# A vision tower's first attention on eight cores: residual and bias products behind the values, other PSUM banks for the transposes, and the second inverse ahead of the last values

## The chip, the cores and the metric

The kernel runs on one Trainium2 chip, on all 8 cores at once. The batch of 16 images is split over the cores, two images each, and no core waits for another: every core runs the same program on its own images. Cores 0 to 3 are one die, cores 4 to 7 the other. The metric is the device time of one launch in microseconds (us), taken from the slowest core. Engines are named as in the profile: PE is TensorE, DVE VectorE, ACT ScalarE, POOL GpSimd.

## The reference

A tokenizer (a patch convolution mixed with a wavelet branch, then separable convolutions) makes 49 tokens of 192 channels from an image; two class tokens are put ahead, so an image has T = 51 tokens. Four layers follow, each a mixer and a feed-forward part with a residual around both: an RWKV mixer with a dense feed-forward part, a first attention with a top-1 mixture of eight experts, a second attention (12 heads of 64) with soft routing over experts, and a causal third attention with a top-2 mixture. The change is in the first attention:

```
H = 8; hd = C // H; g = hd // 3; scale = hd ** (-0.5)
q, k, v = qkv[0], qkv[1], qkv[2]
q3, q4, q5 = q[..., :g], q[..., g:2 * g], q[..., 2 * g:]      # k and v likewise
x3 = merge(_attn(q4, concat[k3, k4], concat[v3, v4], scale))
x4 = merge(_attn(q5, concat[k3, k5], concat[v3, v5], scale))
x5 = merge(_attn(q5, concat[k4, k5], concat[v4, v5], scale))
out = concatenate([x3, x4, x5], axis=2)
return out @ w_proj.T + b_proj
...
h = h + _L1_attn_ref(_layernorm(h, axis=-1), L1_attn_w_qkv, L1_attn_w_proj, L1_attn_b_proj)
```

Each head is cut into thirds of 8 channels. Three attentions of 8 heads over doubled keys are computed, 24 softmaxes per image in all. All of it is float32. The last line is what the moved products compute: the residual `h` and the bias `b_proj` are added to the projection.

## The kernel before

The two images of a core are padded to 64 rows each, so that tokens lie on 128 partitions (`NX` = 128) and most tensors of a layer are one tile. The program is written out by hand, engine by engine, with semaphores. There is no scheduler: what stands first in a function runs first on its engine. PSUM has 8 banks, and a bank is used again once the engine that reads it has counted up a semaphore. TensorE holds its place with dummy products where it would be idle: `stay_warm` (L180 to L183) issues n bf16 products of 128x512 on a tile that nobody reads, and the table `WARM` says how many at each place.

The first attention is `attn_pe`, `attn_act` and `attn_dve` with `c.tag == "a1"`. On TensorE:

1. Queries and keys (L759) go to banks 0 (queries), 1 and 2 (keys). ACT and DVE copy them out.
2. The scores: four groups in banks 4 to 7 (L774, L775). Their operands are slices of 8 channels, so 8 rows by 64 columns of weights.
3. The values (L784): 4 products of 128x192, float32, into bank 3. Each float32 product stands as two MATMUL records in the profile. Then 4 dummy products (`WARM["softmax"]["a1"]` = 4).
4. `turn_pair(g)`: the exponentials of the g-th attention are transposed by TensorE (L795), 4 transposes to a turn, two turns to a pair, 24 in all. Turn t writes bank `TURN_BANKS[t]` = 0, 1, 4, 5, 0, 1. A turn into a bank that held scores needs all three subtractions of DVE done (`arg` 3); turns 4 and 5 need the copy of turn 0 and 1 (`turn_ev`). ACT copies each turn out (L922).
5. `weigh_pair(g)`: the transposed exponentials weigh the values (L805), 32 products of 32x64 into bank 2, 3 or 6.
6. `inverse_turned`: the reciprocals of the softmax sums, spread out by DVE (L998), are transposed as well (L849), 4 for attentions 0 and 1 in bank 7, then 2 for attention 2 in bank 4. ACT copies them out (L926), and DVE multiplies the weighed values by them into `ht` (L1003), counting up `o_ev` three times.
7. `residual_pe` (L551, L553): products with the identity put `h` and the bias row into bank 5, and `project_pe` (L559) adds the projection, 6 products of 128x192 (12 records). Products 0, 2 and 4 wait for `o_ev` 1, 2 and 3.

ACT's order is: values out (L961, 4 copies), three exponentials (L919), six turns out (L922), two inverses out (L926). DVE's is: maxima, three subtractions with two instructions each (L990), three times sum, reciprocal and spread (L996 to L998), three products (L1003). DVE's next work, the statistics of the following normalization (L476), waits for `proj_mm`, the end of the projection.

Of the kernel before, what the change touches and what calls it, by code (L numbers as in the profile page):

```python
# [31 lines left out]
D = 192  # L32
# [64 lines left out]
def vit_tower(nc, a, out):  # L97
    ctx = ExitStack()
    with ctx:
# [374 lines left out]

        def statistics_dve(v, x):
            dve_chain.link(v.bn_stats(stats[:, :], x))  # L476
            v.bn_aggr(mv[:, :], stats[:, :]).then_inc(S["ln_stat"], 1)  # L477

        def normalize_dve(v, n):
            link = dve_chain.link  # L480
            x = h[:, :]
            if n - 1 in PROJECTIONS:
                v.wait_ge(S["proj_mm"], PROJECTIONS.index(n - 1) + 1)
                x = ps[:, 5, 0:D]
            statistics_dve(v, x)
            if n - 1 in PROJECTIONS:
                v.tensor_copy(h[:, :], x).then_inc(S["resid"], 1)
                v.wait_ge(S["ln_stat"], n + 2)
                v.wait_ge(S["resid"], n)
            v.wait_ge(S["ln_std"], n + 2)  # L490
            link(v.reciprocal(rstd[:, :], std[:, :]))
            if n == SOFT:
                link(v.tensor_scalar(rstd[:, :], rstd[:, :], live[:, 1:2], None, ALU.mult))
            for half in range(2):
                if n not in PACKED:
                    cols = slice(half * DH, half * DH + DH)
                    out, x = xn[:, cols], h[:, cols]
                elif half == 0:
                    out, x = xn[:, 0:128], h[:, 0:128]
                else:  # L500
                    out = xn[:, 128:256].rearrange("p (a n) -> p a n", a=2)
                    x = h[:, 128:D].unsqueeze(1).to_broadcast([128, 2, 64])
                v.tensor_scalar(out, x, mv[:, 0:1], rstd[:, :], ALU.subtract, ALU.mult).then_inc(S["ln_xn"], 1)
# [45 lines left out]
        def residual_pe(pe, bias=None):  # L549

            pe.matmul(ps[:, 5, 0:D], ident[:, :], h[:, :], start=True, stop=False)  # L551
            if bias is not None:
                pe.matmul(ps[:, 5, 0:D], ident[:, :], row(bias), start=False, stop=False)  # L553

        def project_pe(pe, chunks, arrived=lambda chunk: None):

            for c, (lhs, w) in enumerate(chunks):
                arrived(c)
                m = pe.matmul(ps[:, 5, 0:D], lhs, w, start=False, stop=c == len(chunks) - 1)  # L559
# [142 lines left out]
        class Attn:  # L702


            def __init__(self, n, tag, groups, per, rows, nq, nk, nch, vw, units, scale, wo, fill):
# [37 lines left out]
                self.k_banks = [self.q_banks[-1] + 1 + i // 4 for i in range(nk * nch)]  # L743
                self.v_bank = [(6, 0), (7, 0)] if tag == "a2" else [(3, 0), (3, vw)]
# [4 lines left out]
        def attn_pe(pe, c):  # L749
# [35 lines left out]
            m.then_inc(c.sems["v_mm"], 1)  # L785
            stay_warm(pe, WARM["softmax"][c.tag], 2)


            def turn(t):
                if t == 2:  # L790
# [3 lines left out]
                for i in range(c.per_turn):  # L794
                    m = pe.transpose(ps[:, TURN_BANKS[t], 128 * i:128 * i + 128],  # L795
# [40 lines left out]
            if c.tag == "a1":  # L836
# [9 lines left out]
                def inverse_turned(bank, first, n):  # L846
                    pe.wait_ge(c.sems["inverse"], (first + n) // 2)
                    for i in range(n):
# [10 lines left out]
                inverse_turned(*INVERSES[0])  # L859
                weigh_pair(2)  # L860
                inverse_turned(*INVERSES[1])
                residual_pe(pe, "l1_b")
# [12 lines left out]
            if c.tag == "a1":  # L875
                project_pe(pe, [(ht[:, k, :], c.w_o[:, k, :]) for k in range(6)],
                           lambda k: pe.wait_ge(c.sems["o_ev"], k // 2 + 1))
# [12 lines left out]
        TURN_BANKS = [0, 1, 4, 5, 0, 1]  # L890
        INVERSES = [(7, 0, 4), (4, 4, 2)]
# [46 lines left out]
        def turned_out(eng, c, copy):  # L938

            turns = 0  # L940
            for u0 in range(0, c.units, c.fill):
                for u in range(u0, u0 + c.fill, 4):
                    nu = min(4, u0 + c.fill - u)
                    eng.wait_ge(c.sems["turn_mm"], turns + 1)
                    copy(c.pt[:, u:u + nu, :].rearrange("p u t -> p (u t)"), ps[:, TURN_BANKS[turns], 0:128 * nu])\
# [917 lines left out]
```

## Time and profile before

Three runs of the kernel gave 248.31, 247.91 and 250.64 us, so a median of 248.31 us. The profiled execution took 249.21 us; the span of its slowest core, core 6, is 247.4 us, which leaves 1.8 us around the span.

| core 6, profiled execution | value |
|---|---|
| PE busy | 231.7 us, 94% of the span |
| PE weight loads busy | 179.7 us, 73% |
| DVE busy | 121.1 us, 49% |
| ACT busy | 99.5 us, 40% |
| POOL busy | 57.4 us, 23% |
| chain that ended last | PE 75%, DVE 13%, ACT 3%, DMA 3%, issue 2% |
| dummy products (L183) | 175 MATMULs, 46.8 us busy, 395 ns mean |

Spans of the cores run from 243.4 us (core 3) to 247.4 us (core 6). PE's busy share counts dummy products, so it does not say that TensorE has no room: the chain of waits does. In the page's 40 slices the granted TensorE clock, in tenths of full speed, is below 9 in two slices alone, the eleventh and the twelfth (`PEclk` 7 and 5, about 62 to 74 us of the span). The first attention lies there.

### The profile page before, as it was taken

Reading aid. Unit: us, or ns where it says so; the run is one execution under the profiler, and the core shown is the slowest. Engines: PE = TensorE matmul, PEld = TensorE weight load, DVE = VectorE, ACT = ScalarE, POOL = GpSimd, SP = SyncE. Lnnn points to the kernel's source line nnn. Section 1 sums busy time; section 2 is a strip of 40 time slices with the busy share of each in tenths; the row PEclk is TensorE's granted clock in tenths of the full one; section 3 lists DMA queues with packets and bytes.
Section 4 is the critical chain, followed back from the end, with each engine's and each line's share of the span. In section 5 each row is a group of like instructions: output and inputs, shape, how many; then the busy total and the mean of one; then the engine's idle time right before and its main releaser. Section 6 shows DMA issues by size and latency. Waiting matters only on the chain.

```text
span 247.4 us, 4630 instructions; the slowest of 8 cores (243.4 to 247.4 us)
## 1 busy us (share of the span) xinstructions
PE 231.7 (94%) x1851; PEld 179.7 (73%) x1867; DVE 121.1 (49%) x339; ACT 99.5 (40%) x195; POOL 57.4 (23%) x76
## 2 busy tenths in 40 slices
PE   7998899799989999999999998889999899899994
PEld 3786657388868799999595756785967557669993
DVE  2858758612782531312416349796153343454632
ACT  3633245173086520102425357785244222572112
POOL 5998912600000400069000006270000010000000
PEclk9999999999759999999999999999999999999998
DMA  6999999995000595599896094000000000000000
GB/s 135 262 255 232 241 380 310 340 323 213 3 0 3 133 249 131 137 269 268 222 267 185 1 265 164 3 0 0 3 0 3 0 3 0 3 0 3 0 3 13
DMA packets 9766, 31.03 MB, mean 125 GB/s; under 512 B 1792, under 2 KB 3116, under 8 KB 9520
## 3 DMA queue, kind: packets, MB, share of 16 engines
q1 hardware_dynamic: 9600, 30.14, 43.5%
q10 hardware_dynamic: 144, 0.59, 0.7%
q8 instruction: 15, 0.25, 0.4%
q14 instruction: 7, 0.06, 0.1%
HBM read 30.64 MB, written 0.08 MB: 124 GB/s over the span
## 4 chain that ended last, share of the span: by engine, by line
PE 75%; DVE 13%; ACT 3%; DMA 3%; issue 2%; SPq 1%; DVEq 0%; ACTq 0%
PE ps L1099 9%; PE ps L1119 9%; PE ps L183 7%; PE ps L1104 6%; PE ps L759 5%; PE ps L1328 5%; PE ps L1348 4%; DMA early<-in_pl_w 3%; PE ps L784 3%; PE ps L559 2%; PE ps L1317 2%; PE ps L795 2%; DVE early L402 2%; PE ps L1318 2%; PE ps L1285 1%
## 5 line engine op out<-in xcount | busy, mean ns | idle before, releaser
L183 PE MATMUL ps<-idle 128*128 128x512 bf16 x175 | 46.8, 395 | 2.5 <-POOL idle L1638 1.3
L183 PEld LDWEIGHTS ps<-idle 128*128 128x128 bf16 x191 | 19.3, 103 | 18.4 <-issue 3.2
L178 ACT ACT_TABLE_LOAD x21 | 26.9, 1283 | 1.1 <-PEq L1854 0.7
L1132 ACT ACTIVATE early<-ps 128x408 f32<-128x408 f32 (+2 forms) x18 | 7.6, 423 | 41.7 <-PE ps L1104 41.6
L1191 DVE TENSOR_TENSOR ht<-early,ps 128x408 f32<-128x408 f32 (+2 forms) x18 | 8.5, 471 | 30.9 <-ACT early L1132 30.1
L1099 PE MATMUL ps<-xm,big_w 128*128 128x102 f32 (+1 forms) x192 | 22.5, 267 | 0.0
L1099 PEld LDWEIGHTS ps<-xm,big_w 128*128 128x128 f32 (+1 forms) x192 | 22.0, 182 | 0.1
L1119 PE MATMUL ps<-big_w,ht 128*128 128x192 f32 (+1 forms) x96 | 19.7, 343 | 0.0
L1408 POOL CAST soft_w_high<-big_w 97x1536 fp32r<-97x1536 f32 x4 | 5.8, 1462 | 59.3 <-PE ps L1306 37.7
L1119 PEld LDWEIGHTS ps<-big_w,ht 128*128 128x128 f32 (+1 forms) x96 | 15.2, 189 | 1.8 <-DVE ht L1191 0.3
L384 POOL TENSOR_SCALAR early<-ident,vec 96x96 f32<-96x96 f32 x27 | 14.3, 549 | 2.1 <-DMA ident<-in_ident 2.1
L1410 POOL TENSOR_TENSOR soft_w_low<-big_w,soft_w_high 97x1536 fp32r<-97x1536 f32 x4 | 14.5, 3614 | 0.3
L1104 PE MATMUL ps<-xm,big_w 64*128 64x102 f32 (+1 forms) x192 | 13.9, 277 | 0.0
L759 PEld LDWEIGHTS ps<-xt_store,attn_w 96*128 96x128 f32 x112 | 12.7, 192 | 1.3 <-DVE xt_store L527 1.3
L759 PE MATMUL ps<-xt_store,attn_w 96*128 96x102 f32 (+1 forms) x112 | 13.2, 277 | 0.0
L1104 PEld LDWEIGHTS ps<-xm,big_w 64*128 64x128 f32 (+1 forms) x192 | 11.1, 178 | 1.6
L1317 PE MATMUL ps<-xw,dispatch_high 128*128 128x384 f32 x32 | 11.4, 357 | 0.8 <-issue 0.8
L508 ACT ACTIVATE std<-mv,eps 128x1 f32<-128x1 f32 x9 | 2.7, 295 | 22.1 <-DVE mv L477 22.0
L1318 PE MATMUL ps<-xw,dispatch_low 128*128 128x384 f32 x32 | 10.8, 337 | 0.0
L1518 DVE TENSOR_TENSOR xw<-ps,xw 64x768 fp32r<-64x768 f32 x8 | 7.6, 955 | 4.5 <-ACT xw L1443 4.4
L402 DVE SCALAR_TENSOR_TENSOR early<-early,vec 96x98 f32<-96x98 f32 x35 | 9.4, 334 | 0.0
L1348 PEld LDWEIGHTS ps<-big_w,ht 128*128 128x128 f32 x48 | 7.7, 190 | 2.3 <-DVE ht L1529 2.3
(252 smaller groups left out, 412.8 us busy)
## 6 DMA issues: line engine op xcount, KB each, us to landing
big_w<-in_m_up SPq DMA_DIRECT2D x8, 768.0 KB, 20.4
big_w<-in_soft_w SPq DMA_DIRECT2D x8, 576.0 KB
big_w<-in_m_down SPq DMA_DIRECT2D x8, 384.0 KB, 21.2
big_w<-in_m_up SPq DMA_DIRECT2D x8, 288.0 KB, 5.9
attn_w<-in_a_k SPq DMA_DIRECT2D x2, 576.0 KB, 12.1
big_w<-in_m_down SPq DMA_DIRECT2D x8, 144.0 KB, 7.2
attn_w<-in_m_shared_up SPq DMA_DIRECT2D x1, 1152.0 KB, 8.1
rows<-in_rows SPq DMA_DIRECT2D x1, 872.5 KB
```

The costliest lines, as they stand in the source:

```text
L178: act.activation(warm[:, c:c + 1], eps[:, :], fn)
L183: pe.matmul(ps[:, bank, :], idle[:, 0:128], idle, start=True, stop=True)
L384: ins = pool.tensor_scalar(diagonal[CONVS.index(name)][:, tap, :], ident[0:DH, 0:DH], w, None, ALU.mult)
L402: ins = v.scalar_tensor_tensor(to, x, w, to, ALU.mult, ALU.add)
L759: m = pe.matmul(o, w[:, k, i, :], x, start=k == 0, stop=k == 1)
L1099: pe.matmul(ps[0:rows_, 2 * (e % 2) + w, NT * m4:NT * m4 + NT], up[:, w, rows_ * m4:rows_ * m4 + rows_], x, start=m4 == 0, stop=False)
L1104: m = pe.matmul(ps[0:rows_, 2 * (e % 2) + w, NT * m4:NT * m4 + NT], up[at, 2, rows_ * m4:rows_ * m4 + rows_], tok(xm[at, 1, :])[:, :, 0:T] ...
L1119: m = pe.matmul(ps[:, 4 + e % 2, 0:D], x[:, m4, :], down[:, m4, :], start=m4 == 0, stop=m4 == nc_ - 1)
L1317: pe.matmul(o, dt_hi[b][:, c0:c0 + 128], xw[q % 2][b][:, cols], start=True, stop=False)
L1318: m = pe.matmul(o, dt_lo[b][:, c0:c0 + 128], xw[q % 2][b][:, cols], start=False, stop=True)
L1348: m = pe.matmul(ps[:, 4, 0:D], ub[:, m6, :], soft_w[q][1][:, m6, :], start=m6 == 0, stop=m6 == 5)
L1410: pool.tensor_tensor(w1_lo[e], soft_w[e][0], w1_hi[e % 2], ALU.subtract).then_inc(SS["w_split"], 1)
```

## The change

`residual_pe` of the first attention moves from behind the last inverse to directly behind the values, ahead of the 4 dummy products, and the bank in which residual, bias and projection add up becomes 1 instead of 5 for this attention alone; DVE reads its statistics and `h` from there. The turns of this attention go to banks 0, 4, 5, 7, 0, 4 instead of 0, 1, 4, 5, 0, 1, since bank 1 is taken; hence turn 1, not turn 2, is the first into a former score bank and waits for `arg` 3. The second inverse goes to bank 5 and is issued before `weigh_pair(2)`. Both inverses wait for the copy of the turn that used their bank. Nothing is added to or removed from the work of any engine. (Where the new code says `c.turn_banks`, the other two attentions keep their banks 0 and 1.)

```diff
--- before.py
+++ after.py
@@ -472,6 +472,10 @@
 
 
 
+        def proj_bank(n):
+
+            return 1 if n == 2 else 5
+
         def statistics_dve(v, x):
             dve_chain.link(v.bn_stats(stats[:, :], x))
             v.bn_aggr(mv[:, :], stats[:, :]).then_inc(S["ln_stat"], 1)
@@ -481,7 +485,7 @@
             x = h[:, :]
             if n - 1 in PROJECTIONS:
                 v.wait_ge(S["proj_mm"], PROJECTIONS.index(n - 1) + 1)
-                x = ps[:, 5, 0:D]
+                x = ps[:, proj_bank(n - 1), 0:D]
             statistics_dve(v, x)
             if n - 1 in PROJECTIONS:
                 v.tensor_copy(h[:, :], x).then_inc(S["resid"], 1)
@@ -546,17 +550,17 @@
 
 
 
-        def residual_pe(pe, bias=None):
-
-            pe.matmul(ps[:, 5, 0:D], ident[:, :], h[:, :], start=True, stop=False)
+        def residual_pe(pe, bias=None, bank=5):
+
+            pe.matmul(ps[:, bank, 0:D], ident[:, :], h[:, :], start=True, stop=False)
             if bias is not None:
-                pe.matmul(ps[:, 5, 0:D], ident[:, :], row(bias), start=False, stop=False)
-
-        def project_pe(pe, chunks, arrived=lambda chunk: None):
+                pe.matmul(ps[:, bank, 0:D], ident[:, :], row(bias), start=False, stop=False)
+
+        def project_pe(pe, chunks, arrived=lambda chunk: None, bank=5):
 
             for c, (lhs, w) in enumerate(chunks):
                 arrived(c)
-                m = pe.matmul(ps[:, 5, 0:D], lhs, w, start=False, stop=c == len(chunks) - 1)
+                m = pe.matmul(ps[:, bank, 0:D], lhs, w, start=False, stop=c == len(chunks) - 1)
             m.then_inc(S["proj_mm"], 1)
 
 
@@ -741,6 +745,7 @@
                 assert at + max(D, 64 * units if tag == "a1" else 0) <= EARLY
                 self.q_banks = [i // 4 for i in range(nq * nch)]
                 self.k_banks = [self.q_banks[-1] + 1 + i // 4 for i in range(nk * nch)]
+                self.turn_banks = [0, 4, 5, 7, 0, 4] if tag == "a1" else [0, 1]
                 self.v_bank = [(6, 0), (7, 0)] if tag == "a2" else [(3, 0), (3, vw)]
                 own = {"a1": "o_loaded inverse inverse_mm inverse_ev", "a2": "p_ready", "a3": "o_mm"}[tag]
                 self.sems = {name: sem(f"{tag}_{name}") for name in
@@ -783,16 +788,18 @@
                 for k in range(2):
                     m = pe.matmul(ps[:, bank, at:at + c.vw], xt[:, k, :], c.w_v[:, k, par, :], start=k == 0, stop=k == 1)
             m.then_inc(c.sems["v_mm"], 1)
+            if c.tag == "a1":
+                residual_pe(pe, "l1_b", proj_bank(c.n))
             stay_warm(pe, WARM["softmax"][c.tag], 2)
 
 
             def turn(t):
-                if t == 2:
+                if t == 1 and c.tag == "a1":
                     pe.wait_ge(c.sems["arg"], 3)
                 if t >= 4:
                     pe.wait_ge(c.sems["turn_ev"], t - 3)
                 for i in range(c.per_turn):
-                    m = pe.transpose(ps[:, TURN_BANKS[t], 128 * i:128 * i + 128],
+                    m = pe.transpose(ps[:, c.turn_banks[t], 128 * i:128 * i + 128],
                                      c.p[:, c.per_turn * t + i, :, :].rearrange("p s t -> p (s t)"), ident[:, :])
                 m.then_inc(c.sems["turn_mm"], 1)
 
@@ -845,6 +852,7 @@
 
                 def inverse_turned(bank, first, n):
                     pe.wait_ge(c.sems["inverse"], (first + n) // 2)
+                    pe.wait_ge(c.sems["turn_ev"], c.turn_banks.index(bank) + 1)
                     for i in range(n):
                         m = pe.transpose(ps[:, bank, 128 * i:128 * i + 128],
                                          c.spread[:, first + i, :, :].rearrange("p j d -> p (j d)"), ident[:, :])
@@ -857,9 +865,8 @@
                 turn_pair(2)
                 weigh_pair(1)
                 inverse_turned(*INVERSES[0])
+                inverse_turned(*INVERSES[1])
                 weigh_pair(2)
-                inverse_turned(*INVERSES[1])
-                residual_pe(pe, "l1_b")
                 stay_warm(pe, WARM["weigh"][c.tag], 0)
                 pe.wait_ge(c.sems["o_loaded"], 16)
             else:
@@ -874,7 +881,7 @@
                 stay_warm(pe, WARM["weigh"][c.tag], 0)
             if c.tag == "a1":
                 project_pe(pe, [(ht[:, k, :], c.w_o[:, k, :]) for k in range(6)],
-                           lambda k: pe.wait_ge(c.sems["o_ev"], k // 2 + 1))
+                           lambda k: pe.wait_ge(c.sems["o_ev"], k // 2 + 1), proj_bank(c.n))
             elif c.tag == "a2":
                 pe.wait_ge(c.sems["o_ev"], 2)
                 project_pe(pe, [(ht[:, k, :], c.w_o[:, k, :]) for k in range(6)])
@@ -887,8 +894,7 @@
                 project_pe(pe, [(ht[0:DH, k, :], c.w_o[:, k, :]) for k in range(2)])
 
         S_BANK = 4
-        TURN_BANKS = [0, 1, 4, 5, 0, 1]
-        INVERSES = [(7, 0, 4), (4, 4, 2)]
+        INVERSES = [(7, 0, 4), (5, 4, 2)]
         O_BANKS = [2, 3, 6]
 
         def by_bank(banks):
@@ -942,7 +948,7 @@
                 for u in range(u0, u0 + c.fill, 4):
                     nu = min(4, u0 + c.fill - u)
                     eng.wait_ge(c.sems["turn_mm"], turns + 1)
-                    copy(c.pt[:, u:u + nu, :].rearrange("p u t -> p (u t)"), ps[:, TURN_BANKS[turns], 0:128 * nu])\
+                    copy(c.pt[:, u:u + nu, :].rearrange("p u t -> p (u t)"), ps[:, c.turn_banks[turns], 0:128 * nu])\
                         .then_inc(c.sems["turn_ev"], 1)
                     turns += 1
 
```

TensorE's queue behind the values, before (a wait is named by its semaphore; L784 the values, L183 dummy products, L795 turns 0 and 1 and then 2 and 3):

```order
L784 MATMUL ps<-attn_w,xt_store 128x192 x4
L183 MATMUL ps<-idle 128x512 x4
L795 MATMUL ps<-ident,early 128x128 [waits a1_exp]
L795 MATMUL ps<-ident,early 128x128 x7
L795 MATMUL ps<-ident,early 128x128 [waits a1_arg,a1_exp]
L795 MATMUL ps<-ident,early 128x128 x7
```

and now (L789 the values, L555 residual, L557 bias, L802 turns):

```order
L789 MATMUL ps<-attn_w,xt_store 128x192 x4
L555 MATMUL ps<-h,ident 128x192
L557 MATMUL ps<-rows,ident 128x192
L183 MATMUL ps<-idle 128x512 x4
L802 MATMUL ps<-ident,early 128x128 [waits a1_exp]
L802 MATMUL ps<-ident,early 128x128 x3
L802 MATMUL ps<-ident,early 128x128 [waits a1_arg]
L802 MATMUL ps<-ident,early 128x128 x3
L802 MATMUL ps<-ident,early 128x128 [waits a1_exp]
L802 MATMUL ps<-ident,early 128x128 x7
```

Residual and bias stand between the values and the dummy products, and the wait for `a1_arg` has moved ahead by one turn, apart from the wait for the second exponential.

TensorE's queue from the first inverse to the projection, before (L849 inverses, L805 weighing, L551 and L553 residual and bias, L559 projection):

```order
L849 MATMUL ps<-ident,early 128x128 [waits a1_inverse]
L849 MATMUL ps<-ident,early 128x128 x3
L805 MATMUL ps<-early 32x64 [waits a1_turn_ev]
L805 MATMUL ps<-early 32x64 x7
L805 MATMUL ps<-early 32x64 [waits a1_turn_ev]
L805 MATMUL ps<-early 32x64 x7
L849 MATMUL ps<-ident,early 128x128 [waits a1_inverse]
L849 MATMUL ps<-ident,early 128x128
L551 MATMUL ps<-h,ident 128x192
L553 MATMUL ps<-rows,ident 128x192
L559 MATMUL ps<-attn_w,ht 128x192 [waits a1_o_ev,a1_o_loaded]
L559 MATMUL ps<-attn_w,ht 128x192 [waits a1_o_ev] x5
```

and now (L857 inverses, L812 weighing, L563 projection):

```order
L857 MATMUL ps<-ident,early 128x128 [waits a1_turn_ev,a1_inverse]
L857 MATMUL ps<-ident,early 128x128 x3
L857 MATMUL ps<-ident,early 128x128 [waits a1_turn_ev,a1_inverse]
L857 MATMUL ps<-ident,early 128x128
L812 MATMUL ps<-early 32x64 [waits a1_turn_ev]
L812 MATMUL ps<-early 32x64 x7
L812 MATMUL ps<-early 32x64 [waits a1_turn_ev]
L812 MATMUL ps<-early 32x64 x7
L563 MATMUL ps<-attn_w,ht 128x192 [waits a1_o_ev,a1_o_loaded]
L563 MATMUL ps<-attn_w,ht 128x192 [waits a1_o_ev] x5
```

The second inverse stands ahead of the last weighing, and nothing is left between that weighing and the projection's wait for `a1_o_ev`.

## Rows read from the trace of the kernel before

**Rows 1.** Spans and mean granted clock of four cores.

```profile
core 0: 244.2 us, clock 1.000
...
core 4: 246.0 us, clock 0.993
...
core 6: 247.4 us, clock 0.976
core 7: 246.9 us, clock 0.976
```

**Rows 2.** Chain of waits, core 6, 62 to 84 us: start, us, what.

```profile
65.23 2.87 PE ps L784 x8
...
70.48 3.68 PE ps L795 x16
...
76.78 0.59 PE ps L849 x4
...
78.32 0.33 PE ps L551 x2
78.65 0.33 PE ps L553 x2
78.97 1.95 PE ps L559 x12
```

**Rows 3.** Timeline, core 6: start, us, engine, line, operation, [idle before <-releaser].

```profile
66.53 3.03 DVE L990 TENSOR_TENSOR early<-ps,small 128x408 f32<-128x408 f32 x6
...
68.19 1.34 ACT L961 ACTIVATE early<-ps 64x192 f32<-64x192 f32 x4 [8.38 <-PE ps L784]
68.31 1.49 PE L183 MATMUL ps<-idle 128*128 128x512 bf16 x3 [0.22 <-issue]
...
69.55 2.43 ACT L919 ACTIVATE early<-early 128x816 f32<-128x816 f32 x3
...
70.48 3.68 PE L795 MATMUL ps<-ident,early 128*128 128x128 f32 x16 [0.69 <-ACT early L919]
...
78.10 1.16 DVE L1003 TENSOR_TENSOR ht<-ps,early 128x256 f32<-128x256 f32 x3 [3.12 <-ACT early L926]
```

**Rows 4.** Timeline, core 5.

```profile
69.44 3.52 PE L795 MATMUL ps<-ident,early 128*128 128x128 f32 x16 [0.69 <-ACT early L919]
...
75.08 0.66 PE L849 MATMUL ps<-ident,early 128*128 128x128 f32 x4
```

**Rows 5.** Timeline, core 0.

```profile
64.81 1.57 PE L784 MATMUL ps<-attn_w,xt_store 96*128 96x192 f32 x8
...
66.33 3.03 DVE L990 TENSOR_TENSOR early<-ps,small 128x408 f32<-128x408 f32 x6
...
68.78 1.96 PE L795 MATMUL ps<-ident,early 128*128 128x128 f32 x16 [1.53 <-ACT early L919]
...
71.05 0.83 PE L805 MATMUL ps<-early 128*32 128x64 f32 x32 [0.31 <-ACT early L922]
...
74.80 1.16 DVE L1003 TENSOR_TENSOR ht<-ps,early 128x256 f32<-128x256 f32 x3 [1.01 <-ACT early L926]
...
75.51 2.11 PE L559 MATMUL ps<-attn_w,ht 128*128 128x192 f32 x12
```

**Rows 6.** Windows, core 6: stretch, its us, busy per engine, granted clock, DMA.

```profile
64.80:65.20 0.40, 0.40 (x6) 0.04 (x2) 0.40 (x2) 0.00 (x0) 0.00 (x0) 0.52 0.00 0
74.80:75.20 0.40, 0.40 (x17) 0.23 (x10) 0.19 (x1) 0.00 (x0) 0.00 (x0) 0.68 0.00 0
```

**Rows 7.** Windows, core 5.

```profile
65.60:66.00 0.40, 0.40 (x4) 0.40 (x3) 0.40 (x1) 0.00 (x0) 0.00 (x0) 0.81 0.00 0
72.40:72.80 0.40, 0.40 (x4) 0.31 (x2) 0.40 (x2) 0.40 (x1) 0.00 (x0) 0.66 0.00 0
```

**Rows 8.** Windows, core 2.

```profile
65.20:65.60 0.40, 0.40 (x4) 0.37 (x3) 0.40 (x1) 0.00 (x0) 0.00 (x0) 0.82 0.00 0
68.80:69.20 0.40, 0.40 (x3) 0.00 (x0) 0.40 (x1) 0.39 (x2) 0.00 (x0) 0.91 0.00 0
```

## The prediction

> **What bounds the kernel now.** I read the cores first [rows 1]. The slowest, core 6, takes 247.4 us at a mean granted clock of 0.976; core 0 takes 244.2 us at 1.000. Nothing passes between cores, so something slows core 6 alone, and the clock shows where: the page's slices put it in the first attention, where the change is.
>
> Then the chain of waits of core 6 [rows 2]. From 70.48 us, when the first turns start, to the end of the projection at 80.92 us, it is TensorE without a break: turns, weighing, inverses, residual, bias, projection. Ahead of that it is the values (end 65.23 + 2.87 = 68.10), ACT's four copies and its first exponential. In the timeline TensorE does its four dummy products until 68.31 + 1.49 = 69.80 and then idles 0.69 us for the exponential [rows 3]. So in this stretch every TensorE microsecond counts behind the first turn, and none of it ahead, as long as the queue is empty when the exponential is there.
>
> Core 0, at full clock, is different. From the first value product to the first projection product it takes 75.51 - 64.81 = 10.70 us [rows 5], core 6 78.97 - 65.23 = 13.74 us [rows 2]. These 3.0 us are nearly the whole difference of 3.2 us between the spans [rows 1]. The windows show why. On core 6 the granted clock falls to 0.5 at about 64.8 us, while the score products run, and is back at about 75.0 us [rows 6]; 16 turn records take 3.68 us there, 0.23 each, against 1.96 us, 0.12 each, on core 0 [rows 2, 5]. On core 5 it falls at 65.7 and returns at 72.5, 6.8 us later [rows 7]; on core 2 it falls at 65.3 and returns at 68.8, 3.5 us later [rows 8]. What differs is what TensorE did meanwhile. Core 2 was busy without a gap when its clock came back, core 5 had a hole of 0.69 us ahead of its turns [rows 4], and core 6 had the end of the scores and the same hole [rows 3].
>
> **The change, part by part.**
>
> *Residual and bias move ahead.* They are four records of 128x192, 0.33 + 0.33 = 0.66 us at full clock [rows 2]. At the low clock they are priced by the values, records of the same 192 columns: 2.87 / 8 = 0.36, so 1.44 us [rows 2]. On core 0 they lie in the 1.53 us that TensorE idles ahead of the turns [rows 5]: free. On core 6 they don't fit: 68.10 + 1.44 = 69.54, and the four dummies, 69.80 - 68.10 = 1.70 us [rows 3], end at 71.24. The turns start 0.76 us later than at 70.48. Their cover is gone there, and the dummies behind them are what makes them late.
>
> *What their going opens at the end.* TensorE gives back 0.66 us ahead of the projection, but the first projection product needs DVE's first product. On core 0 DVE starts at 74.80 and takes 1.16 / 3 = 0.39 us for the first; the projection's first record is at 75.51, so 0.32 us of slack at most [rows 5], part of it for the weight load and the semaphore. Bounds: 0 and 0.32; I take 0.15 us gained, near the middle since the load must still be issued. What is late next is the chain first inverse, ACT's copy, DVE's product, which the edit doesn't shorten.
>
> *The second inverse ahead of the last values.* The last weighing moves back by two records, 2 x 0.12 = 0.25 us at full clock; DVE's third product needs it only two products (0.77 us) after the first. The inverse itself needs DVE's third spread. DVE had been idle 1.01 us at 74.80 on core 0, so done at 73.79 [rows 5], before the first inverse ends; on core 6 it was idle for 3.12 us [rows 3]. Nothing gained or lost. The waits for the turn copies are met, as `weigh_pair(1)`, ahead of them, waits for the same copies.
>
> *Turn 1 waits for `arg` 3.* On core 0 the subtractions end at 66.33 + 3.03 = 69.36, turn 0 at 68.78 + 4 x 0.12 = 69.27 [rows 5]: 0.1 to 0.15 us for the latency. Queued behind are the other turns; the weighing then waits 0.31 us for ACT [rows 5], which hides it. Gone, that cover would cost 0.15. On core 6 they end at 69.56, before any turn [rows 3].
>
> *The clock.* This is the unknown, since the trace of before shows no core with residual products in the hole. In the changed kernel core 6 has no hole at all: values, residual, bias, dummies and turns follow each other from 65.2 us. That is nearest to core 5, which had a hole of 0.69 us before the turns and none afterwards, and got its clock back 6.8 us after the fall. For core 6 I take the same, 64.8 + 6.8 = 71.6 us. The bounds are core 2's 3.5 us (68.3) and its own 10.2 us (75.0).
>
> Sum for core 6: turns start 71.24. At the low clock until 71.6: 1.6 records. The other 14.4 at 0.1225 us take 1.76, end 73.36. From the end of the first turns to the end of the first inverse core 5 at full clock takes (75.08 + 0.66) - (69.44 + 3.52) = 2.78 us [rows 4], so 76.14. From there to the projection core 6 took 78.97 - (76.78 + 0.59) = 1.60 us [rows 2], now less 0.15: 77.59 against 78.97, a gain of 1.4 us. Core 7 behaves alike, 246.9 to about 245.6; core 4 gains 0.15, 246.0 to 245.85 [rows 1]. The slowest would be core 6 with 246.0 us, the profiled execution 249.21 - 1.4 = 247.8 us. The profiled execution lay 0.9 us above the median of 248.31, so that median goes to **246.9 us**.
>
> A rule speaks against this. The Trainium skill's page "TensorE: Matmul & The Clock Gate", Part 4 on the PE-mode transpose, says that transposes don't count as work for the clock gate. The rows disagree: core 5 got its clock back at 72.5 us with turns alone since 69.44 [rows 4, 7]. By that rule the result would be the second case below.
>
> **The rivals.**
>
> 1. *The clock comes back no earlier* (15%). The place is core 6's queue between values and turns; the price is the 0.76 us delay; it decides if the clock is still low after about 73 us. With the return at 75.0 as before, 16 turns from 71.24 take 3.68 and end at 74.92; what follows runs at full clock, 2.78 instead of (76.78 + 0.59) - (70.48 + 3.68) = 3.21 us. Net 0.76 - 0.43 - 0.15 = 0.2 us slower: 248.5 us. For it: that core 6's own 10.2 us are what was seen. Against: core 5.
> 2. *Only the end moves* (15%). The slowest core is one whose clock returns in the same way as before, or fell where neither hole nor dummies matter: 0.15 us, 248.2 us.
> 3. *The clock returns as on core 2, or does not fall on the core that is slowest* (12%). Then the turns wait for the exponential as before, and all cores come down to core 4's level or below: 246.0 - 0.15 = 245.85 against 247.4, so 246.8 us; with no fall anywhere down to core 0's 244.2 plus the usual spread, about 245.5 us. Against: the scores that precede the fall are untouched.
> 4. *A new fall behind the turns* (8%). The weighing's narrow products now end in a hole of some 0.3 us ahead of the projection instead of in the residual products. A fall there, lasting core 2's 3.5 us, costs half of that, 1.7 us: 250.0 us. Against: core 0 had 0.31 and 1.53 us of hole and no fall [rows 5].
>
> My forecast has the remaining 50%. That the change does not do what it says is excluded by the order of the queue.
>
> **Numbers.** Which cores fall, and when, differs between eight cores that run the same program, so the slowest core's penalty will differ between executions; the three runs of before spread over 2.7 us. The range of 8 in 10 goes from 245.9 (case 3 and half a microsecond of this spread) to 248.8 (case 1 with 0.3 us on top). A measurement of this kernel can tell about 1% (2.5 us) from no change. Faster by more than that needs 245.8 or less: a part of case 3 and luck, 0.10. Slower by over 1% (above 250.8) is case 4 at its worst, 0.04. Within 1%: 0.86.
>
> **What would show it.** On a core whose clock falls during the scores: L802's first record about 0.7 us later behind the values, no idle time noted before it, and the clock back some 7 us after the fall and not 10. On a core at full clock: turns at the same distance from the values, L563 starting 0.1 to 0.3 us nearer to DVE's first product, TensorE idle before it. I am wrong if the clock of the worst core comes back as late as before, if a fall appears after the turns, or if L563 is held by anything but DVE's product.

## The result

The changed kernel takes 248.3 us (median of 22 runs, 247.21 and up; 248.20 without the one of 279.46), the kernel before, timed again in as many runs, 249.36 us. The ratio is 0.9955, with a 95% interval of 0.9937 to 0.9973: 1.1 us, or 0.45%, faster. It was timed twice more beside the experiments, against the kernel before on the same chip: 0.9984 (0.9957 to 1.0012), an interval that reaches 1, and 0.9968 (0.9949 to 0.9987). (Runs in which a whole die ran at a lower clock for most of the program, such as the one of 279.46 us, are left out of ratios and counts; they occur with either kernel.)

In the profiled execution (248.71 us) the spans run from 243.4 to 246.9 us. Two of the cores, from the cores' view of the changed kernel:

```profile
...
core 3: 246.4 us, clock 1.000
...
core 6: 246.9 us, clock 0.985
```

No core has a mean granted clock below 0.985 in this execution; cores 6 and 7 had 0.976 before [rows 1]. Core 3 is slow although it is at full clock throughout; no core of the execution of before was.

**A core whose clock fell.** The chain of waits of the changed kernel, core 6 (start, us, what), to be laid beside [rows 2]:

```profile
66.37 2.86 PE ps L789 x8
69.23 0.64 PE ps L555 x2
69.87 0.64 PE ps L557 x2
70.51 1.71 PE ps L183 x4
72.22 1.75 PE ps L802 x16
...
76.32 0.60 PE ps L857 x4
...
76.94 0.61 ACT early L932
...
77.64 0.43 DVE ht L1009
78.08 0.14 issue
78.22 2.19 PE ps L563 x12
```

TensorE is in the chain without a break from the values through residual (L555), bias (L557) and dummies (L183) to the turns (L802): the hole is gone. The 16 turn records take 1.75 us instead of 3.68. Behind the first inverse (L857) the chain leaves TensorE for ACT and DVE and returns to the projection (L563). The windows of the same core:

```profile
65.20:65.60 0.40, 0.40 (x13) 0.40 (x7) 0.40 (x1) 0.00 (x0) 0.00 (x0) 0.60 0.00 0
72.00:72.40 0.40, 0.40 (x5) 0.39 (x4) 0.40 (x1) 0.40 (x2) 0.00 (x0) 0.87 0.00 0
```

The mean of 0.60 in the first window says that the level of 0.50 holds for all but the first 0.08 us of it: the clock falls at 65.3 us, while the scores run. The 0.87 says in the same way that it is back at 72.1. That is 6.8 us later, where the kernel before needed 10.2 [rows 6].

Cores start the attention at different times, so I measure the stretch from the first value product to the statistics of the next normalization. Before, core 0 at full clock and then core 6, timeline:

```profile
77.66 0.37 DVE L476 BATCH_NORM_STATS2 stats<-ps 128x6 f32<-128x192 f32 x1 [1.69 <-PE ps L559]
```

```profile
65.16 2.93 PE L784 MATMUL ps<-attn_w,xt_store 96*128 96x192 f32 x8
...
80.96 0.37 DVE L476 BATCH_NORM_STATS2 stats<-ps 128x6 f32<-128x192 f32 x1 [1.69 <-PE ps L559]
```

With the values at 64.81 [rows 5] and 65.16 that is 12.85 us and 15.80 us. In the changed kernel, core 6:

```profile
66.30 2.93 PE L789 MATMUL ps<-attn_w,xt_store 96*128 96x192 f32 x8
...
80.44 0.37 DVE L480 BATCH_NORM_STATS2 stats<-ps 128x6 f32<-128x192 f32 x1 [1.71 <-PE ps L563]
```

That is 14.14 us, 1.66 less. Core 4, the other one with 0.985, has 14.14 too.

**A core at full clock.** Timeline of the changed kernel, core 5, beside [rows 5]:

```profile
64.66 1.57 PE L789 MATMUL ps<-attn_w,xt_store 96*128 96x192 f32 x8
...
68.63 2.17 PE L802 MATMUL ps<-ident,early 128*128 128x128 f32 x16 [0.88 <-ACT early L925]
...
70.89 0.83 PE L812 MATMUL ps<-early 128*32 128x64 f32 x32
...
74.66 1.09 DVE L1009 TENSOR_TENSOR ht<-ps,early 128x256 f32<-128x256 f32 x3 [1.02 <-ACT early L932]
...
75.23 2.19 PE L563 MATMUL ps<-attn_w,ht 128*128 128x192 f32 x12 [0.51 <-DVE ht L1009]
...
77.45 0.36 DVE L480 BATCH_NORM_STATS2 stats<-ps 128x6 f32<-128x192 f32 x1 [1.71 <-PE ps L563]
```

From the values to the statistics it is 12.79 us against 12.85. TensorE now idles 0.51 us for DVE's first product; before, residual and bias stood there.

**The spread of the clock.** A core's mean clock in an execution falls in four groups. Each run lists its cores' spans and clocks, so they can be counted over all runs; for the kernel before I take the 34 runs of the first set of experiments, for the changed kernel the 21 of its first result:

| mean clock of a core | before: share of cores, mean span | changed: share, mean span |
|---|---|---|
| 1.000 (0.998 and up) | 29%, 244.25 us | 37%, 244.18 us |
| 0.988 to 0.995 | 26%, 245.32 | 38%, 244.84 |
| 0.980 to 0.987 | 21%, 245.67 | 25%, 246.00 |
| 0.970 to 0.979 | 23%, 247.38 | none |
| mean over runs of the slowest core | 247.61 | 246.47 |

In 30 of the 34 runs the slowest core of before came from the last group. That group is what the change removes, all but wholly. Over all runs of either kernel the picture is the same: 32, 26, 22 and 21% of the cores before (86 runs), 35, 39, 26 and none now (44 runs).

The profiled executions show what the groups are. In those of the kernel before and the changed kernel a core with a mean clock of 1.000 did not fall in the attention, one with 0.989 to 0.993 was at the low clock for 3.4 us, one with 0.985 or 0.986 for 6.8 us, and one with 0.976 for 10.2 us. The counts read the clock of the whole program, though, and a fall elsewhere is in them too: core 2 of after_again (below) has 0.985 from 3.4 us at the low clock between 10 and 15 us and 3.4 us in the attention. One of the 352 cores of the changed kernel lies between the groups, at 0.980, and with 249.8 us it is the slowest of all; a stretch of 10.2 us or one of 6.8 us and an early one of 3.4 us would fit it, and it was not profiled.

### The profile page after: what moved, and what is told of

The parts are those of the page before. It is cut to its first block, busy times and chain, and to the rows that moved or that the text cites. A ratio compares the mean times of both kernels' runs of the same rounds, so it can differ in the third digit from the quotient of the medians.

```text
span 246.9 us, 4647 instructions; the slowest of 8 cores (243.4 to 246.9 us)
## 1 busy us (share of the span) xinstructions
PE 232.4 (94%) x1867; PEld 178.9 (72%) x1867; DVE 121.4 (49%) x339; ACT 98.9 (40%) x195; POOL 57.0 (23%) x76
## 4 chain that ended last, share of the span: by engine, by line
PE 77%; DVE 13%; ACT 3%; DMA 3%; issue 2%; SPq 1%; DVEq 0%; ACTq 0%
PE ps L1105 9%; PE ps L1125 9%; PE ps L183 8%; PE ps L1110 6%; PE ps L764 5%; PE ps L1334 5%; PE ps L1354 4%; PE ps L789 3%; DMA early<-in_pg_w 3%; PE ps L563 2%; PE ps L1323 2%; DVE early L402 2%; PE ps L1324 2%; PE ps L1291 1%; PE ps L802 1%
## 5 line engine op out<-in xcount | busy, mean ns | idle before, releaser
L183 PE MATMUL ps<-idle 128*128 128x512 bf16 x191 | 50.7, 397 | 1.3 <-POOL idle L1644 1.3
L183 PEld LDWEIGHTS ps<-idle 128*128 128x128 bf16 x191 | 19.4, 103 | 18.6 <-issue 3.5
```

The costliest lines, as they stand in the source:

```text
L183: pe.matmul(ps[:, bank, :], idle[:, 0:128], idle, start=True, stop=True)
```

## The experiments

Theory H (the hole) is the prediction's: the change gains by filling the hole ahead of the turns, so that the clock of the worst cores is back earlier. Theory W (work) says that the products that leave the path behind the turns are the gain. Theory I says it is the order of the second inverse. Ratios are to the kernel before on the same chip, by five rounds. "Stretch" is from the first value product to the next statistics, as above.

### dummies7: the hole filled with dummies alone

```diff
- "softmax": {"a1": 4, ...}
+ "softmax": {"a1": 7, ...}        # in the kernel before
```

> The kernel before with 7 dummy products behind the values instead of 4; residual, bias, inverses and banks stay as they were. Theory H (the hole): what the change gains on the slowest cores comes from filling the idle time ahead of the turns while the granted clock is low, so that the clock is back about 6.8 us after its fall and not 10.2 us; then 3 dummies (3 x 0.43 = 1.28 us at the low clock) do what residual and bias (1.28 us there) do. Residual and bias stay behind the turns, so 0.1 us less at the end: ratio to before 0.996 (about -1.0 us), lowest mean clock of a core 0.985 and not 0.976. Theory W (work off the path): the gain is the 0.66 us of products that leave the chain behind the turns, and the clock returns as it did; then this kernel has no gain, and 0.7 us loss on cores at the low clock, since their turns start later: ratio 1.001 to 1.003, clocks down to 0.976 as before.

Measured: 0.9951 (0.9922 to 0.9981), and no core below 0.98 in the 10 runs counted. Its core 7, whose clock fell early; timeline and windows:

```profile
64.57 2.93 PE L784 MATMUL ps<-attn_w,xt_store 96*128 96x192 f32 x8
67.29 3.18 PE L183 MATMUL ps<-idle 128*128 128x512 bf16 x7
...
70.28 1.94 PE L795 MATMUL ps<-ident,early 128*128 128x128 f32 x16
...
78.77 0.37 DVE L476 BATCH_NORM_STATS2 stats<-ps 128x6 f32<-128x192 f32 x1 [1.69 <-PE ps L559]
```

```profile
63.20:63.60 0.40, 0.40 (x18) 0.40 (x14) 0.40 (x2) 0.00 (x0) 0.00 (x0) 0.88 0.21 41
70.00:70.40 0.40, 0.40 (x3) 0.20 (x2) 0.40 (x1) 0.40 (x1) 0.00 (x0) 0.59 0.00 0
```

No idle time ahead of the turns; the clock falls at 63.5 and is back at 70.3, 6.8 us later. The stretch is 14.20 us, against 14.14 with the change and 15.80 without. So three dummies in an otherwise unchanged kernel give the whole gain but 0.06 us, 1.60 of 1.66 us on such a core. Theory H holds, W falls.

### residual_only and inverse_only: the change in two

```diff
# residual_only, against the changed kernel
-                inverse_turned(*INVERSES[1])
                 weigh_pair(2)
+                inverse_turned(*INVERSES[1])
# inverse_only, against the kernel before
-                weigh_pair(2)
                 inverse_turned(*INVERSES[1])
+                weigh_pair(2)
                 residual_pe(pe, "l1_b")
```

> The changed kernel with the second inverse again behind the last weighing; residual and bias behind the values, bank 1 and the new turn banks stay. Both theories H and W: the projection waits 0.5 us for DVE's first product anyway, the second inverse is 2 records of 0.12 us, and DVE's third product is needed 1.3 us after the projection's start, so the same time as the changed kernel: ratio to before 0.9955. Theory I (the order of the inverse matters): ratio at least 0.001 higher than the changed kernel's, with the projection's fifth product waiting for DVE.

> The kernel before with nothing but the second inverse moved ahead of the last weighing. Theories H and W: nothing, ratio 1.000 (0.998 to 1.002): residual and bias still stand between the last weighing and the projection, and the clock is as before (cores down to 0.976). Theory I: some of the gain is here, ratio 0.998 or less.

Measured: 0.9957 (0.9925 to 0.9989) for the residual part, 1.0017 (0.9993 to 1.0041) for the inverse alone. Residual_only's core 6 has a stretch of 14.14 us, the changed kernel's to the hundredth. In inverse_only the last group is there again (30% of the cores). Its core 4, timeline:

```profile
65.11 2.93 PE L784 MATMUL ps<-attn_w,xt_store 96*128 96x192 f32 x8
...
70.43 3.67 PE L795 MATMUL ps<-ident,early 128*128 128x128 f32 x16 [0.69 <-ACT early L919]
...
81.00 0.37 DVE L476 BATCH_NORM_STATS2 stats<-ps 128x6 f32<-128x192 f32 x1 [1.81 <-PE ps L559]
```

The hole of 0.69 us, the 3.67 us of turns and the stretch, 15.89 us against 15.80, are those of before. Theory I falls: the inverse's place is worth nothing here.

### after_dummies0: a larger hole

```diff
- "softmax": {"a1": 4, ...}
+ "softmax": {"a1": 0, ...}        # in the changed kernel
```

> The changed kernel without the 4 dummy products behind values, residual and bias. Theory W: the gain stays or grows, since the turns of a core at the low clock now start with the exponential and not 0.4 us later: ratio 0.994 to 0.9955. Theory H: at the low clock values, residual and bias end about 1.3 us behind the values, 1.1 us ahead of the exponential, so the hole is larger than before (1.1 against 0.69 us); the clock returns 10.2 us after its fall on the worst cores, mean clocks down to 0.976 or lower appear again, and the gain is gone but for 0.1 us: ratio 0.999 to 1.001. New falls on cores that kept their clock would show as a ratio over 1.001.

Measured: 1.0003 (0.9974 to 1.0033): residual and bias are off the path, and the gain is gone. The last group is back with 12% of the cores (none of them in the profiled execution). In the profiled execution it shows in two ways. Core 0, timeline and windows:

```profile
64.08 1.57 PE L789 MATMUL ps<-attn_w,xt_store 96*128 96x192 f32 x8
...
68.05 3.67 PE L802 MATMUL ps<-ident,early 128*128 128x128 f32 x16 [1.20 <-ACT early L925]
...
78.38 0.37 DVE L480 BATCH_NORM_STATS2 stats<-ps 128x6 f32<-128x192 f32 x1 [1.71 <-PE ps L563]
```

```profile
65.60:66.00 0.40, 0.40 (x4) 0.40 (x2) 0.40 (x1) 0.25 (x1) 0.00 (x0) 0.52 0.00 0
72.40:72.80 0.40, 0.40 (x16) 0.31 (x7) 0.33 (x3) 0.00 (x0) 0.00 (x0) 0.95 0.00 0
```

The clock fell at 65.6, not during the scores but as the values ended, 1.5 us behind their start. Residual, bias and 1.20 us of hole follow, and it is back only at 72.4, 6.8 us later. The turns take 3.67 us and the stretch is 14.30. The changed kernel has its counterpart: its core 0 (values at 64.10) fell 1.5 us behind the start of the values as well, but with the dummies it had no hole. Windows:

```profile
65.40:65.60 0.20, 0.20 (x3) 0.20 (x2) 0.18 (x3) 0.00 (x0) 0.00 (x0) 0.91 0.00 0
68.80:69.00 0.20, 0.20 (x3) 0.20 (x2) 0.20 (x1) 0.20 (x1) 0.00 (x0) 0.56 0.00 0
```

It fell at 65.6 and had the clock back at 69.0, 3.4 us later, and its stretch is 12.82 us. For cores that fall behind the scores, too, filling the hole takes 3.4 us off the time at the low clock. Core 6 kept its clock through the scores and lost it later:

```profile
64.36 1.57 PE L789 MATMUL ps<-attn_w,xt_store 96*128 96x192 f32 x8
...
68.32 2.98 PE L802 MATMUL ps<-ident,early 128*128 128x128 f32 x16 [1.74 <-ACT early L925]
...
78.35 0.37 DVE L480 BATCH_NORM_STATS2 stats<-ps 128x6 f32<-128x192 f32 x1 [1.71 <-PE ps L563]
```

```profile
69.20:69.60 0.40, 0.40 (x5) 0.40 (x4) 0.40 (x1) 0.40 (x1) 0.00 (x0) 0.89 0.00 0
72.80:73.20 0.40, 0.40 (x5) 0.40 (x4) 0.36 (x2) 0.00 (x0) 0.00 (x0) 0.84 0.00 0
```

Here the fall comes at 69.5 us, in the turns, behind a hole of 1.74 us: a stretch of 13.99 us where the values ran at full clock. Core 7 did the same; cores 1, 2 and 4 had the same hole of 1.74 us and kept their clock. So the hole does harm on cores of both kinds. At full clock the changed kernel leaves 0.88 us of it, and none of its profiled cores fell there; neither did the profiled cores 0, 1 and 3 of the kernel before, with 1.53 us [rows 5]. How large a hole at full clock may be is therefore not shown.

### after_dummies3 and after_dummies2: how small a hole is harmless

```diff
- "softmax": {"a1": 4, ...}
+ "softmax": {"a1": 3, ...}        # and 2, in the changed kernel
```

> The changed kernel with 3 dummies behind residual and bias instead of 4. Theory H: at the low clock values (2.75 us), residual and bias (1.28) and 3 dummies (1.28) end 5.31 us behind the start of the values, just when the first exponential is done (5.32), so there is still no hole, the clock comes back 6.8 us after its fall as before, and the turns of the worst cores start 0.39 us earlier: up to 0.2 us less on them, ratio as the changed kernel's or 0.001 less. If the last dummy was needed for the clock, mean clocks of 0.976 come back, and the ratio is 0.003 higher.

> The changed kernel with 2 dummies: at the low clock a hole of 0.43 us ahead of the turns. Theory H, if that hole is enough to keep the clock down (before, 0.69 us was): clocks of 0.976 on some cores again, ratio as before, 0.999 to 1.001. If a hole of 0.43 us does no harm: the time of the kernel with 3 dummies.

Measured beside the changed kernel's 0.9968: 0.9981 (0.9957 to 1.0005) with 3 dummies, 0.9975 (0.9951 to 0.9999) with 2. The intervals lie over each other. Neither kernel had a core below 0.98 in the 12 runs counted (96 cores each), though 19% and 22% of the cores are in the group of 0.980 to 0.987, in which the cores that fall during their scores lie. In neither profile did a core fall during its scores, so for such a core the hole with 2 dummies is an estimate, worked out in the expectation from the times of the changed kernel: 0.43 us. It was harmless by the counts, where 0.69 us was not. A core that fell later can be seen, core 1 of after_dummies2 (values at 65.12), windows and timeline:

```profile
66.60:66.80 0.20, 0.20 (x3) 0.20 (x2) 0.17 (x1) 0.02 (x1) 0.00 (x0) 0.78 0.00 0
70.00:70.20 0.20, 0.20 (x3) 0.20 (x3) 0.20 (x1) 0.20 (x1) 0.00 (x0) 0.69 0.00 0
```

```profile
69.08 2.45 PE L802 MATMUL ps<-ident,early 128*128 128x128 f32 x16 [0.41 <-ACT early L925]
```

It fell at 66.7, 1.6 us behind the start of the values, had 0.41 us of hole at the low clock, and was back at 70.1, 3.4 us later, where core 0 of after_dummies0 with 1.20 us of hole needed 6.8. The 0.2 us that earlier turns might have given is not to be seen at this resolution.

### after_scores, vf_110, vf_111: can the fall be prevented

```diff
- "scores": {"a1": (0, 0, 0, 0), ...}
+ "scores": {"a1": (1, 1, 1, 0), ...}      # after_scores, vf_111; (0, 1, 1, 0) in vf_110
# vf_110, vf_111 and values_first: value products ahead of the scores
-            stay_warm(pe, WARM["copies"][c.tag], S_BANK)
+            value_products()                 # for a1, in place of 3 dummies
```

> The changed kernel with one dummy product (0.21 us at full clock) behind each of the first three groups of score products. Theory S: it is the stretch of score products, 2.8 us of products with 8 rows of weights, that lets the clock fall; with full-sized products between them it falls on fewer cores or on none. Each core's values start 0.64 us later, and so do the turns; if no core falls, the worst lose their 1.36 us of penalty: ratio to before 0.993. If the falls are not due to the scores: clocks down to 0.985 as before and 0.64 us more everywhere, ratio 0.998.

> The changed kernel with the value products ahead of the score products, in place of the 3 dummies that bridge the copies of queries and keys (the four value products take 1.31 us there, the dummies 0.64), and one dummy behind the second and the third group of scores, in bank 2. The exponentials no longer wait for the values but for DVE's subtractions: turns at full clock start 0 to 0.3 us later, counted from the layer's start, and values never run at the low clock. If two dummies are enough to hold the clock, ratio 0.991 to 0.993; if not, the worst cores lose some 1.4 us as they do in the changed kernel: 0.995 to 0.997.

> The same with a dummy behind each of the first three groups of scores. DVE's last maximum waits 0.2 us more for its scores. If theory S holds and three dummies keep the clock where two don't, ratio 0.992; if two are enough, 0.001 more than the kernel with two; if the clock falls all the same, 0.996.

Measured: 1.0163 (1.0134 to 1.0192), 1.0053 (1.0030 to 1.0075) and 1.0133 (1.0105 to 1.0161). All three lost, and both halves of the expectation missed. A dummy costs far more than its 0.21 us. Timeline of after_scores, core 0, still at full clock:

```profile
62.37 0.40 PE L779 MATMUL ps<-early 8*64 8x102 f32 x4
...
63.04 0.47 PE L780 MATMUL ps<-early 8*64 8x153 f32 x4
...
63.44 0.39 PE L183 MATMUL ps<-idle 128*128 128x512 bf16 x1
...
63.76 0.40 PE L779 MATMUL ps<-early 8*64 8x102 f32 x4
```

From one group's start to the next one's it is 63.76 - 62.37 = 1.39 us, against (64.81 - 62.20) / 4 = 0.65 us on core 0 of before, where all four groups follow each other directly. The dummy, full-sized, starts at 63.44, as the last small products end (63.04 + 0.47 = 63.51), and the next small product at 63.76, as the dummy ends (63.44 + 0.39 = 63.83). A group by itself takes 63.51 - 62.37 = 1.14 us; where one follows another in 0.65 us, they must overlap, and the dummy takes that away. And the clock was not held: no core of the 16 runs counted of the three kernels (128 cores) stayed at 1.000, while 28 to 37% of the cores do in each set of runs of the kernels before and after. In after_scores the scores are spread over 6.5 us (62.37 to 68.84 on core 0) instead of 2.6, and every core falls. That fits theory S, that the fall is the score stretch's doing. It does not show what in the stretch does it: the 8 rows of the products, or the changes between kinds of product, which the dummies multiplied.

### values_first: the values out of the low clock

> The changed kernel with the value products ahead of the score products, in place of the 3 dummies there, no dummies between the scores, and 6 instead of 4 behind residual and bias. The stretch of scores is 2.8 us as in the changed kernel, so the clock falls as often, and not on every core as it did with dummies between the scores. At full clock the turns start 0.17 us later. At the low clock the values are out of the way and the turns start 1.7 us earlier than in the changed kernel, but more of them run at the low clock until it is back 6.8 us after its fall: worst cores 0 to 0.8 us faster. Ratio to the changed kernel 0.998 to 1.001.

The edit is the one above, with no dummies between the scores and 6 behind the bias. Measured: 0.9990 (0.9962 to 1.0017), beside 0.9968. Its cores at full clock have a span of 244.90 us against 244.21 for the changed kernel on the same chip, 0.7 us more where 0.17 was expected. A core at full clock, timeline:

```profile
61.33 1.49 PE L770 MATMUL ps<-attn_w,xt_store 96*128 96x192 f32 x8
...
68.91 0.65 PE L808 MATMUL ps<-ident,early 128*128 128x128 f32 x4 [1.34 <-ACT early L931]
...
69.95 1.53 PE L808 MATMUL ps<-ident,early 128*128 128x128 f32 x12 [0.39 <-DVE early L1002]
```

The scores start behind the values and 0.6 us later, and DVE's subtractions with them: turn 1 stands 0.39 us for `arg` 3. The worst cores gain as hoped (0.980 to 0.987: 245.68 against 246.20 us), and only 12% are of that group; 77% now lie at 0.988 to 0.995, and 10% stay at full clock instead of 35%. Fewer bad cores, and a higher floor for all of them: nothing won, and against the changed kernel it is 0.9990 / 0.9968 = 1.002, just outside the 0.998 to 1.001 expected. The slowest core of the profiled execution shows one more loss: core 7 kept its clock through the scores, stood 1.34 us for the exponential and 0.39 us for `arg` 3, and fell at 72.25 us, in the turns; its time from the values to the statistics is 18.01 us against 16.81 on core 3, at full clock.

### after_again and after_third

> The changed kernel again, beside the next ones on the same chip: ratio to before 0.9955 (0.994 to 0.997), mean clocks of cores down to 0.985, none at 0.976.

> The changed kernel once more, beside the next three on the same chip: ratio to before 0.997 (0.994 to 0.999), the middle of its two results so far; mean clocks of cores down to 0.985, none at 0.976.

The same kernel as the changed one: 0.9984 and 0.9968, as told above. The first misses its expected 0.994 to 0.997, the second is as expected. No core in the 23 runs counted is below 0.98; the one at 0.980 is in after_again. Beside after_again the cores at full clock of both kernels took 0.4 to 0.5 us more than elsewhere (244.66 and 244.78 us); why is open. No kernel tried beats the changed one by more than the intervals allow.

## Why the prediction was right or wrong

**The level of the number was wrong.** The sum gave 247.8 us for an execution like the profiled one (249.21 - 1.4), and I then moved it down by 0.9 us, onto the median of the three runs, to 246.9. Over 22 runs the kernel before has a median of 249.36 us, so the profiled execution was an ordinary one, and three runs with 248.31 in the middle were luck. Measured were 248.3 us. The step that failed is "that median goes to 246.9 us": from the 249.36 us that the kernel before really takes, 246.9 us would be a gain of 2.5 us, where the sum had found 1.4 and 1.1 were measured. Without that step the miss is 0.5 us, of which 0.3 is the gain and the rest the level of the one execution.

**From one core to eight: mis-sized.** "The slowest would be core 6 with 246.0 us" took all other spans as given. The mean of the worst group fell by what was forecast for its cores, from 247.38 us to 246.00 us for the group that is now the worst: 1.4 us. The slowest core of a run fell by 1.1 us in the table above, by 0.9 us over all 86 and 44 runs counted (247.57 to 246.70). The rest lies, as far as the runs show it, in when the cores start. In the changed kernel's profile core 3 runs at full clock and takes 246.4 us, since its values start late. Its chain of waits and its timeline:

```profile
4.00 9.51 DMA early<-in_pl_w
```

```profile
67.28 1.57 PE L789 MATMUL ps<-attn_w,xt_store 96*128 96x192 f32 x8
```

It waits for the load of `pl_w` until 13.5 us, and its values start at 67.28 us, 2.6 us behind core 5's. Once the clock's penalty shrinks to 1.4 us, such starts decide more often: the slowest core had a clock above 0.988 in 10 of 86 runs before and in 11 of 44 after. I had put this scatter into the range and not into the sum.

**The clock: right.** "For core 6 I take the same, 64.8 + 6.8 = 71.6 us", that is 6.8 us after the fall: measured 6.8 on cores 4 and 6 of the changed kernel and on cores 1 and 7 of dummies7, the cores of these two profiles that fell during their scores. The rival that the clock comes back no earlier occurred in no profile, and by the mean clocks on at most one of the 352 cores of 44 runs. Two of the readings behind this step are a little off: by the shares of the windows core 5 of before fell at 65.85 and was back at 72.67 [rows 7], core 2 at 65.46 and 68.87 [rows 8]. The durations stand, 6.8 us and, for core 2, 3.4 instead of 3.5.

**Residual and bias at the low clock: mis-sized.** Priced 0.36 us a record from the values, 1.44 us in all; they took 0.32, 1.28 us. With the dummies the turns enter core 6's chain 72.22 - 66.37 = 5.85 us behind the values, where I had 71.24 - 65.23 = 6.01.

**The turns of core 6: mis-sized by more, with luck.** The fall came 65.28 - 66.37 = 1.1 us ahead of the values, not 64.8 - 65.23 = 0.4 as in the execution of before. So the clock, back after the forecast 6.8 us, was there before the turns (72.1 against 72.22), and the 16 records take 1.75 us where the sum has 73.36 - 71.24 = 2.12. Core 6 gained 1.66 us from values to statistics against 1.4 forecast, and the chain adds up to it: 0.16 us more for the start of the turns, 0.37 for the turns, 0.15 for the way from the first inverse to the projection (1.30 against 1.45); less 0.17 for the way to that inverse (2.95 against 2.78) and 0.23 for the projection itself (80.44 - 78.22 against 80.96 - 78.97). That makes 0.28 us, the difference of 0.26 but for rounding.

**What opens at the end: mis-sized.** Taken 0.15 us, between 0 and 0.32. The projection's first record comes 10.57 us behind the values instead of 10.70, so 0.13 us earlier, but the 12 records then take 2.19 us instead of 2.11 [rows 5]: 0.06 us are left at the statistics. That the projection would then take longer was not in the sum. The chain inverse, ACT, DVE is what bounds its start, as foretold; dummies7, which leaves residual and bias in place, gives the same 0.06.

**Turn 1's wait: right in kind.** On core 5 the 16 turn records take 2.17 us instead of 1.96, 0.21 us where I had 0.1 to 0.15, and the weighing starts 6.23 us behind the values, 6.24 before: hidden by the wait for ACT. In values_first the wait is 0.39 us and no longer covered: at full clock (core 3) the weighing starts 2.67 us behind the first turn, on core 5 of the changed kernel 70.89 - 68.63 = 2.26.

**The second inverse: right,** nothing, by inverse_only (1.0017, 0.9993 to 1.0041) and residual_only.

**The rule on transposes.** The page "TensorE: Matmul & The Clock Gate" of the Trainium skill, Part 4, has transposes not count as work for the gate. On core 6 of the changed kernel the clock came back just as the turns began, behind products of other kinds, which says nothing on it. Core 0 of after_dummies0 points the way that core 5 of before did [rows 4, 7], but less clearly: it stood until 68.05, then did turns for 3.67 us, and the clock was back at 72.4, 0.7 us after the last of them, with weighing products in between. What settles it for these float32 transposes is core 5 of before, whose clock came back with nothing but turns since 69.44.

**A new fall behind the turns** did not occur in any profiled core of the changed kernel, though the hole ahead of the projection is 0.5 us and not 0.3. Falls within the turns did occur, in after_dummies0 behind 1.74 us of hole ahead of them, and in values_first behind 1.34 and 0.39 us.

**The chances.** The change is within 1%, as the 0.86 said, and the interval does not reach 1. Against the median of three runs the number said faster by 0.6%, against the 249.36 us of 22 runs it would be 1.0%; measured is 0.45% (0.27% to 0.63%).

## What to carry to other kernels

Before counting microseconds of work, look at each core's granted clock: here 0.66 us of products that left the path were worth 0.06 us, and filling 0.69 us of idle time ahead of them was worth 1.60 us on the cores that set the time. After a stretch in which the clock falls, leave TensorE as small a hole as you can until it is back, with work moved there or with dummies, whichever is at hand: one number in a table did as much as the whole change. And compare with enough runs of before: a penalty that strikes cores by chance makes a median of three worth little, and the slowest of eight gains less than the core that was looked at.

## What the runs showed of the hardware

- The time until the clock is back depends on holes well under a microsecond: on cores that fell during their scores 6.8 us without one and 10.2 us with 0.69 us; on cores that fell as the values ended 3.4 us without one and with 0.41 us, and 6.8 us with 1.20 us. In the profiled executions of all kernels here the stretch at the low clock, once begun in the first attention, lasted about 3.4, 6.8 or 10.2 us.
- Putting one full-sized product of 0.21 us (128x512, bf16) between two groups of scores, which are products of 8 rows by 64 columns, lengthened a group by 0.74 us (1.39 against 0.65).
- The clock can fall while the profile counts the engine as fully busy: 0.40 of 0.40 us in the window 65.20:65.60 of core 6, in the middle of the score products. A full busy share did not protect it.
